# Moving operands of VectorE's large steps from SBUF to PSUM in a graph layer with gathers

**Profile.** One profiled execution on the slowest core, in us unless ns is written; L12 is line 12 of the kernel. 1 busy time (PEld: TensorE's weight loads), 2 busy tenths in 40 slices (PEclk: granted clock), 3 DMA queues, 4 the chain that ended last, 5 costly groups with the idle time before them and its releaser, 6 DMA issues.

```text
span 3388.9 us, 35329 instructions
## 1 busy us (share of the span) xinstructions
PE 2152.2 (64%) x10858; PEld 1631.7 (48%) x10858; DVE 1422.5 (42%) x3218; ACT 955.5 (28%) x2221; POOL 1656.6 (49%) x1705
## 2 busy tenths in 40 slices
PE   1146666667767775655456455564565557999998
PEld 0135545545445443433334333343343346999997
DVE  8512222334444443332333323333333335777777
ACT  5422222212222221111111111111111114656565
POOL 4566666565555555666566656666566630000000
PEclk9978888878778777777777777777767678999999
DMA  7633333233333333333333333333333322212221
GB/s 221 201 107 112 114 110 111 80 106 104 93 103 104 98 95 101 97 103 98 98 101 100 103 97 99 99 100 104 95 100 103 102 67 77 75 61 69 74 74 58
DMA packets 205189, 340.30 MB, mean 100 GB/s; under 512 B 33117, under 2 KB 151130, under 8 KB 205114
## 3 DMA queue, kind: packets, MB, share of 16 engines
q0 software_dynamic: 80160, 219.14, 22.1%
q1 hardware_dynamic: 124538, 119.81, 11.0%
q10 hardware_dynamic: 416, 0.39, 0.0%
HBM read 288.01 MB, written 51.20 MB: 100 GB/s over the span
## 4 chain that ended last, share of the span: by engine, by line
PE 43%; another core or an unknown queue 32%; issue 10%; ACT 7%; DVE 6%; DMA 1%; SPq 1%; ACTq 0%; POOL 0%; POOLq 0%; DVEq 0%
PE pd L1287 8%; PE pd L1091 6%; PE pa L1272 4%; PE pc L1272 4%; PE pa L1241 3%; PE pd L992 3%; PE pa L1240 3%; PE pd L1102 2%; PE pd L1084 2%; PE pc L1002 2%; PE pd L1131 1%; PE pc L1142 1%; PE pd L1105 1%; PE pd L1106 1%
## 5 line engine op out<-in xcount | busy, mean ns | idle before, releaser
L671 POOL DMA_INDIRECT ring<-xn_table,idxb x1661 | 1597.1, 962 | 1033.4 <-issue 613.9
L1241 PE MATMUL pa<-ring,ohh 128*128 128x257 f16 x1661 | 472.9, 306 | 76.4 <-issue 76.3
L1240 PE MATMUL pa<-ring,ohh 128*128 128x256 f16 x1661 | 470.3, 304 | 71.6 <-issue 60.8
L1084 PE MATMUL pd<-work,KS_s 128*128 128x256 f32 x196 | 106.8, 646 | 473.1 <-DVE work L1532 373.6
L1287 PE MATMUL pd<-parts 128*128 128x256 f32 (+1 forms) x1568 | 312.2, 282 | 1.8 <-DVE parts L1731 1.8
L1084 PEld LDWEIGHTS pd<-work,KS_s 128*128 128x128 f32 x196 | 49.3, 310 | 489.8 <-DVE work L1532 381.9
L1241 PEld LDWEIGHTS pa<-ring,ohh 128*128 128x128 f16 x1661 | 180.0, 108 | 202.0 <-issue 127.3
L1091 PE MATMUL pd<-mats,work 128*128 128x256 f32 x784 | 267.6, 474 | 1.9 <-issue 0.9
L1287 PEld LDWEIGHTS pd<-parts 128*128 128x128 f32 (+1 forms) x1568 | 253.1, 188 | 10.3 <-DVE parts L1731 2.4
L1488 DVE TENSOR_TENSOR ohh<-pc,edges 128x512 f16<-128x512 f32 (+1 forms) x307 | 214.3, 718 | 103.4 <-PE pa L1241 63.2
L765 ACT ACTIVATE ring<-pa 128x257 f32<-128x257 f32 x196 | 75.4, 385 | 611.9 <-remote 290.8
(11 more groups left out here) (205 smaller groups left out, 3782.5 us busy)
## 6 DMA issues: line engine op xcount, KB each, us to landing
ring<-xn_table,idxb POOLq DMA_INDIRECT x1661
yT<-in_x SPq DMA_DIRECT2D x48, 512.0 KB
xn_table<-ring SPq DMA_DIRECT2D x24, 512.0 KB, 5.5
x_rows<-work SPq DMA_DIRECT2D x48, 256.0 KB
y_rows<-work SPq DMA_DIRECT2D x48, 256.0 KB
work<-y_rows SPq DMA_DIRECT2D x24, 512.0 KB, 4.2
work<-x_rows SPq DMA_DIRECT2D x24, 512.0 KB, 3.6
out<-work SPq DMA_DIRECT2D x24, 512.0 KB, 3.1
```

The source lines that it names most:

```text
L671: pool.indirect_dma_start(out=msgs[:, k, 0:PARTS * D], out_offset=None, in_=xn_table[:, :], in_offset=bass.IndirectOffsetOnAxis(ap=idxb[:, ...
L1084: ins = mm(pd[:, 0, c * BN:(c + 1) * BN], KS_s[:, c, :], pq[:, c * BN:(c + 1) * BN], start=True, stop=True)
L1240: mm(pa[:, t % 2, 0:D], oh[:, slot, :], msgs[:, k, 0:D], start=begins, stop=False, skip_group_check=True)
L1241: ins = mm(pa[:, t % 2, 0:D + 1], oh[:, slot, :], msgs[:, k, D:2 * D + 1], start=False, stop=ends, skip_group_check=True)
```

**Old kernel.**

| | before |
|---|---|
| median of 3 runs | 3395.53 us |
| the profiled execution, time / span | 3390.39 us / 3388.9 us |
| mean granted TensorE clock | 0.808 of full |
| busy: TensorE matmul, VectorE, ScalarE, GpSimd | 64%, 42%, 28%, 49% |
| gather loads of GpSimd (L671) | 1661, mean 962 ns |
| GpSimd busy from 1600 to 2300 us | 433.77 us, 454 operations |
| VectorE, one reciprocal of 128x512 (L1540) | 3353 ns, 49 of them |
| ScalarE, one Relu of 128x512 from PSUM (L797) | 598 ns |

**Reference program.**

```python
xn = layernorm(x)                                   # x: 12500 x 256, 212500 edges sorted by dst
agg = segment_sum(xn[src], dst) / max(counts, 1)    # the gather
gnn = relu(agg @ W_l.T + b_l + xn @ W_r.T) + xn
q = elu(xn @ wq + bq) + 1                           # 8 heads of 32
k = elu(xn @ wk + bk) + 1
v = xn @ wv + bv
kv, k_sum = einsum('lhd,lhe->hde', k, v), sum(k)
mix = (q @ kv / (q . k_sum + 1e-6)) @ wo + bo
x = x + gnn + mix
y = layernorm(x)
x = x + layernorm(ffn(y) + y) * gamma + beta        # two chosen experts of eight
```

**Modification.** The large VectorE steps that read two operands from SBUF now read one from PSUM. The halves of strips are no longer added by VectorE: ScalarE writes scaled halves to a new tile `mixed`, and TensorE adds them while it turns the sums, by matmuls with the identity. VectorE adds the counts alone. The query bias, with one added, goes into the product by a matmul of one row, so that ScalarE makes one exponential (bias -1) in place of two exponentials and two biased copies, and the feature step reads the product from PSUM. The normaliser is made in place in PSUM, where the reciprocal also works. The row of numbers lies in bank 3 of `pd` for the early blocks, so both halves of the keys, and the turned sums of the early blocks, use bank 2. Some waits follow these buffers.

```diff
--- before.py
+++ after.py
@@ -127,7 +127,6 @@
         blo_b, gamma_b, beta_b = sb("blo_b", [P, 2 * D]), sb("gamma_b", [P, D]), sb("beta_b", [P, D])
         M_s, KS_s = sb("M_s", [P, C, D]), sb("KS_s", [P, C, P])
         Wr_s = sb("Wr_s", [P, C, NE])
-        bq_c, bq1_c = sb("bq_c", [P, C]), sb("bq1_c", [P, C])
         br_r = sb("br_r", [1, NE])
         ident, ones = sb("ident", [P, P]), sb("ones", [P, P])
         ones_h = sb("ones_h", [P, P], F16)
@@ -205,9 +204,11 @@
 
 
         xr0, xn2, xT2, pq, qb, aggS, rl, x1, yr = (work[:, n * 512:(n + 1) * 512] for n in range(9))
+        bq_r = qb[0:1, 0:D]
         XR1 = MSGS + KEPT * SW
         xr = [xr0, ring[:, XR1:XR1 + 2 * D]]
-        assert XR1 + 2 * D <= RING
+        mixed = ring[:, XR1 + 2 * D:XR1 + 4 * D].rearrange("p (g d) -> p g d", g=2)
+        assert XR1 + 4 * D <= RING
 
 
         late_at = [0, PART_WORDS]
@@ -310,6 +311,13 @@
 
             for m in range(XB):
                 eng.wait_ge(s[f"xn_stored{m}"], 16 * len(range(m, NQ + 1, XB)) + (16 * (len(TAILS) - 1) if m == NQ % XB else 0))
+
+        LOW, HIGH = slice(0, STRIP), slice(STRIP, P)
+
+        def other_halves(d, u):
+
+            halves = [(LOW, NS * u, 0), (HIGH, NS * u + 2, 0), (LOW, NS * u + 2, 1)]
+            return halves if is_int(d, NB - 1) else halves + [(HIGH, (NS * u + 4) % KEPT, 1)]
 
         def over_late(eng, body):
 
@@ -563,10 +571,8 @@
             edge_list(dst)
             for t, v in ((blo_b[:, 0:D], b_l), (blo_b[:, D:2 * D], bo), (gamma_b, gamma), (beta_b, beta)):
                 sp.dma_start(t[:, :], v.partition_broadcast(P)).then_inc(s["biases_loaded"], 16)
-            for t, v in ((bv_r, bv), (br_r, br)):
+            for t, v in ((bv_r, bv), (br_r, br), (bq_r, bq)):
                 sp.dma_start(t[:, :], v.rearrange("(a n) -> a n", a=1)).then_inc(s["biases_loaded"], 16)
-            sp.dma_start(bq_c[:, :], bq.rearrange("(c p) -> p c", p=P), allow_slow_non_contiguous=True)\
-                .then_inc(s["biases_loaded"], 16)
 
             for q in range(NQ + 1):
                 sp.wait_ge(s["xn_ready"], q + 1)
@@ -767,9 +773,13 @@
 
             def scale_sums(d, u):
                 act.wait_ge(s["cnt_rec"], d + 1)
+                wait(act, s["agg_made"], d)
                 for g in range(2):
                     own = strips[:, NS * u + 2 * g + 1, 0:D]
-                    ins = nc.scalar.activation(own, own, ACT.Copy, scale=cnts[:, g:g + 1])
+                    nc.scalar.activation(own, own, ACT.Copy, scale=cnts[:, g:g + 1])
+                for part, n, g in other_halves(d, u):
+                    ins = nc.scalar.activation(mixed[part, g, :], strips[part, n, 0:D], ACT.Copy,
+                                               scale=cnts[part, g:g + 1])
                 ins.then_inc(s["strips_scaled"], 1)
 
             def block_xnT(b):
@@ -783,13 +793,7 @@
                 act.wait_ge(s["q_made"], b + 1)
                 wait(act, s["qhat_made"], b)
                 wait(act, s["o_made"], b)
-                for c in range(C):
-                    nc.scalar.activation(pq[:, c * BN:(c + 1) * BN], pd[:, 1, c * BN:(c + 1) * BN], ACT.Exp,
-                                         bias=bq_c[:, c:c + 1])
-                for c in range(C):
-                    ins = nc.scalar.activation(qb[:, c * BN:(c + 1) * BN], pd[:, 1, c * BN:(c + 1) * BN],
-                                               ACT.Identity, bias=bq1_c[:, c:c + 1])
-                ins.then_inc(s["eq_made"], 1)
+                nc.scalar.activation(pq, pd[:, 1, :], ACT.Exp, bias=minus1[:, :]).then_inc(s["eq_made"], 1)
 
             def rectified(d):
                 act.wait_ge(s["o_made"], d + 1)
@@ -985,11 +989,12 @@
                     return
                 if pr == 0:
                     pe.wait_ge(s["xt_made"], kq + 1)
+                    wait(pe, s["agg_taken"], b if kq > KEYS_OF[b][0] else b - 1)
                 else:
-                    wait(pe, s["agg_taken"], b if kq > KEYS_OF[b][0] else b - 1)
+                    pe.wait_ge(s["kb_made"], 2 * kq + 1)
                 for t, n in key_tiles(kq, pr):
                     for c in range(C):
-                        ins = mm(pd[0:n, 2 + pr, (t % 2) * D:(t % 2 + 1) * D], xTb[kq % 2][:, c, t * P:t * P + n],
+                        ins = mm(pd[0:n, 2, (t % 2) * D:(t % 2 + 1) * D], xTb[kq % 2][:, c, t * P:t * P + n],
                                  wk_s[:, c, :], start=c == 0, stop=c == C - 1)
                 ins.then_inc(s["k_made"], 1)
 
@@ -1060,7 +1065,7 @@
 
             def turn_xn(d):
                 pe.wait_ge(s["xn2_ready"], d + 1)
-                wait(pe, s["nrm_eps"], d)
+                wait(pe, s["qhat_made"], d)
                 for h in range(2):
                     n = TAILS[h] if is_int(d, NB - 1) else P
                     for c in range(C):
@@ -1072,8 +1077,9 @@
                 pe.wait_ge(s["xt2_ready"], d + 1)
                 wait(pe, s["yt_ready"], d - 1)
                 for c in range(C):
-                    ins = mm(pd[:, 1, o * BN:(o + 1) * BN], wq_s[:, c, o * P:(o + 1) * P],
-                             xT2[:, c * BN:(c + 1) * BN], start=c == 0, stop=c == C - 1)
+                    mm(pd[:, 1, o * BN:(o + 1) * BN], wq_s[:, c, o * P:(o + 1) * P],
+                       xT2[:, c * BN:(c + 1) * BN], start=c == 0, stop=False)
+                ins = mm(pd[:, 1, o * BN:(o + 1) * BN], bq_r[0:1, o * P:(o + 1) * P], ones[0:1, :].unsqueeze(1).to_broadcast([1, 2, P]), start=False, stop=True)
                 if o == C - 1:
                     ins.then_inc(s["q_made"], 1)
 
@@ -1124,7 +1130,7 @@
             def turn_y(d):
                 pe.wait_ge(s["y_made"], d + 1)
                 if not is_int(d, NB - 1):
-                    pe.wait_ge(s["eq_made"], d + 2)
+                    pe.wait_ge(s["phq_made"], d + 2)
                 for h in range(2):
                     n = TAILS[h] if is_int(d, NB - 1) else P
                     for c in range(C):
@@ -1137,10 +1143,11 @@
 
                 pe.wait_ge(s["strips_scaled"], d + 1)
                 wait(pe, s["agg_taken"], d)
-                for g in range(2):
-                    for c in range(C):
-                        ins = nc.tensor.transpose(to[:, c * BN + g * P:c * BN + (g + 1) * P],
-                                                  strips[:, NS * u + 2 * g + 1, c * P:(c + 1) * P], ident[:, :])
+                for c in range(C):
+                    for g in range(2):
+                        o, at_c = to[:, c * BN + g * P:c * BN + (g + 1) * P], slice(c * P, (c + 1) * P)
+                        mm(o, strips[:, NS * u + 2 * g + 1, at_c], ident[:, :], start=True, stop=False)
+                        ins = mm(o, mixed[:, g, at_c], ident[:, :], start=False, stop=True)
                 ins.then_inc(s["agg_made"], 1)
 
             DENSE = {1: (mixed_product, 0, 1), 2: (mixed_product, 1, 1), 12: (neighbour_product, 0, 1),
@@ -1170,13 +1177,13 @@
                     o = j * (11 if len(KEYS_OF[b]) > 2 else 17)
                     if k == o:
                         turn_rows(kq)
-                    if k in (o + 3, o + 4):
-                        keys(kq, k - o - 3, b)
-                    if k in (o + 7, o + 8):
-                        add_keys(kq, k - o - 7)
+                    if k in (o + 3, o + 5):
+                        keys(kq, (k - o - 3) // 2, b)
+                    if k in (o + 7, o + 9):
+                        add_keys(kq, (k - o - 7) // 2)
                 if k == 10 and b > 0:
                     pe.wait_ge(s["kb_made"], 2 * KEYS_OF[b][0] + 2)
-                    turn_sums(b - 1, 1 - u, pd[:, 3, :])
+                    turn_sums(b - 1, 1 - u, pd[:, 2, :])
 
             def double_work(b, k, u):
 
@@ -1372,7 +1379,7 @@
                 if pr == 1 and q == NQ:
                     return
                 dve.wait_ge(s["k_made"], 2 * q + pr + 1)
-                V.tensor_tensor(pair(kb1[pr]), pair(pd[:, 2 + pr, :]), bc(b1k_b[:, :], 2), ALU.add)\
+                V.tensor_tensor(pair(kb1[pr]), pair(pd[:, 2, :]), bc(b1k_b[:, :], 2), ALU.add)\
                     .then_inc(s["kb_made"], 1)
 
             def feature(q, pr):
@@ -1426,7 +1433,7 @@
                     dve.wait_ge(s["wlr_turned"], 1)
                     V.tensor_copy(wlT[:, :, :], pair(pa[:, 0, :]))
                     V.tensor_copy(wrT[:, :, :], pair(pa[:, 1, :])).then_inc(s["wlr_taken"], 1)
-                    V.tensor_scalar(bq1_c[:, :], bq_c[:, :], 1.0, None, ALU.add)
+                    V.tensor_scalar(bq_r[:, :], bq_r[:, :], 1.0, None, ALU.add)
                     dve.wait_ge(s["raw_taken"], 2 * NG)
                     dve.wait_ge(s["raw_float"], 2)
                     V.tensor_scalar(inside[0], rel, 0.0, None, ALU.is_ge).then_inc(s["mask_step"], 1)
@@ -1457,7 +1464,9 @@
             dve.wait_ge(s["iota_float"], 1)
             dve.wait_ge(s["raw_taken"], 2 * NG)
             table_stored(dve)
```

(37 more changed lines are left out.)

**Effect.** New time over old: 1.012, so slower.

| | before | changed |
|---|---|---|
| median, 10 runs each | 3377.98 us | 3422.70 us |
| lowest to highest | 3354.96 to 3396.49 us | 3391.64 to 3443.21 us |
| ratio to before, 95% interval | | 1.012 [1.0078, 1.0163] |
| profiled execution, time / span | 3390.39 / 3388.9 us | 3402.44 / 3400.9 us |
| mean of one gather load | 962 ns | 948 ns |

The changed kernel is 1.2% slower, about 41 us, where 37 us (1.1%) faster was forecast. The ratio compares undisturbed runs alone, so it is not exactly that of the two medians.

A forecast was written before the change was run, and what follows sets the result against it. The gather stage was taken as GpSimd's load issue, 42.5 us of a late block's 52 us, plus mostly two gaps. Gains of 30 + 12 less 5 made 37 us, giving 3358 us, range 3300 to 3408.

The forecast's parts named there:

- ScalarE's shorter work before the row numbers: In 49 blocks, one activation replaces four, so row numbers and GpSimd come about 0.8 us earlier; 30 us gain counted.
- Loads of GpSimd fall back in length: Before the join of the strips, the lengthened gather load shortens by 0.38 us a block; 12 us gain counted.
- The charge of 5 us for the added work: Longer ScalarE scaling, eight short matmuls and the shared key bank, nearly offset by VectorE's lost join; 5 us loss.
- the strongest for a slower kernel: Scaling and added matmuls in the cycle releasing next gathers, 1 us a block unpaid: about 3440 us; slower had chance 0.13.

**Why the prediction was wrong.**

**The outcome.** The kernel became 1.2% slower, about 41 us. The change has three parts: the strips (ScalarE scales the halves, TensorE adds them), the queries (bias by matmul, one exponential, VectorE's operands in PSUM), and the keys with the row of numbers that VectorE's one-hot steps read. Two causes are shown. The row of numbers in PSUM costs 1.2%: with that single edit taken back the changed kernel measured 0.9999 [0.9971, 1.0026] of before in place of 1.012 [1.0078, 1.0163]. What it should then still have gained, 1.3% from the queries and 0.4% from the strips as each part measured alone, is lost where the two meet: together they measured 1.0004 [0.9971, 1.0037]. There the two one-row matmuls a block that add the query bias lie bare on the way to GpSimd's next row numbers; leaving them out of the changed kernel took it from 1.012 to 0.9846 [0.9783, 0.9909], about 92 us. How much of these 92 us came through the granted clock, 0.76 in place of 0.72 from 1400 to 2700 us, is not separated. Each ratio is to the kernel before as timed beside it, whose median was 3377.98 us beside the changed kernel and 3394.24 and 3397.66 us beside the other two; by the raw medians of the changed kernels the two differences are 22 us and 70 us.

**ScalarE's shorter work before the row numbers, 30 us: about right in size, wrong in place.** It was reckoned at 0.8 us earlier row numbers in each of 49 blocks. The single exponential took 0.69 us, against an estimate of 0.6 us, where the four activations before took 1.57 us from the first start to the last end (2006.21 to 2007.78 us). The query part alone measured 0.987, 44 us faster. But it won next to nothing in the late blocks: from 1400 to 2700 us GpSimd issued 844 loads against 842. It won in the blocks that carry the dense work of two: 339 loads against 316 from 740 to 1300 us. That its total came near the forecast is in part luck: it was won in another place.

**Loads of GpSimd fall back in length, 12 us: right as a duration, its worth in time not shown.** The mean load went from 962 to 948 ns, 23 us over 1661 loads, and the load beside the join of the strips from 1.33 to 0.94 us. A VectorE step with two SBUF operands appears to have held it: with the strips part alone, which takes that step away, the mean load from 1400 to 2700 us already fell from 958 to 948 ns. The Trainium skill, page "SBUF — State Buffer", section "SBUF: two separate sides", says that such a step and a GpSimd operation that reads SBUF shut each other out for a whole instruction. By that rule the traces agree, with the 0.39 us beside the join. What it was worth in time no run separates. GpSimd did not set the pace everywhere: in a late block of 52 us its 34 loads, 1.25 us apart, need 42.5 us, and the rest it waited for others. The gain of 0.4% of the strips part alone may hold it.

**The charge of 5 us for the added work: this step failed.** It covered ScalarE's longer scaling of the sums, the short matmuls that add the halves and the query bias, and the bank that the keys share, and treated them as nearly even with the join that VectorE lost. It counted eight matmuls more and three half strips; by the program it was six matmuls more a block (eight in place of four for the sums, and two for the bias) and four half strips. From VectorE's first join step to its copy of the turned sums it was 4.2 us before (2034.33 to 2038.53 us) and 8.0 us after (2047.60 to 2055.55 us); the four halves took 2.05 us. That longer way was indeed free, even a small gain, as the strips part alone showed with 0.996; in company it was not: with the strips part alone put back the changed kernel measured 0.9935 [0.9908, 0.9962] in place of 1.012. The bias matmuls were not free in the whole: 2.45 us of the 6.65 us from the first query product to the exponential, in a block where GpSimd stood idle for just that, and about 92 us over the kernel (1.9 us a block). In the query part alone they were mostly covered: in 22 of 27 late blocks TensorE's completion of the query products reached ScalarE over 3 us late in any case. They were not covered in all, and perhaps not free there either: the whole without them, with the 1.2% of the row taken off as well, would be about 0.973 (an estimate from the ratios), below the 0.983 that strips and queries alone multiply to. The forecast named this way as the strongest for a slower kernel, the added matmuls in the cycle that releases the next gathers, but at 0.13 gave it too little.

**The row of numbers: the step that was missing.** The change also moved the row of numbers that VectorE compares with in its one-hot steps from SBUF to PSUM, in the blocks up to about 740 us. The one-hot steps kept their length (695 ns from SBUF, 683 ns from PSUM, for 128x512), and the early loads became shorter: 979 ns on average before, 959 ns with the part on keys and row alone, from 187 to 600 us. Both speak for no change or a gain, and the prediction charged nothing. The timed runs give the cost in two pairs that differ by this edit alone: 1.0135 against 1.0017 without the other parts, and 1.012 against 0.9999 with them. The shared bank for the keys, which the forecast did count among its costs, showed none: with the row left in SBUF it measured 1.0017 [0.9991, 1.0043]. Why a one-hot step that leaves GpSimd alone makes the early stage slower stays open. What the traces show is more time that GpSimd waits, before it may load again, for TensorE to have used a batch of gathered rows, from 187 to 740 us: 78.0 us with the row in PSUM against 29.9 us with it in SBUF in the pair without the other parts. One trace in four with the row in PSUM, that of the changed kernel, does not show it (37.6 us). A run with the row in PSUM and the keys in two banks was not tried, as no bank was free for it.

**Adding the terms.** The sum took the parts as independent. Measured alone the three multiply to 0.996 x 0.987 x 1.0135 = 0.996; together they measured 1.012. The strips part by itself ends GpSimd's waits for ScalarE's row numbers (161.4 us to 7.3 us from 1400 to 2700 us) but brings others, so that all idle time falls only from 494.5 to 482.3 us; with the query part added it is 508.1 us, 99.3 us of it waits for row numbers. In loads issued against the kernel before, the query part alone stood 23 ahead from 740 to 1300 us and 2 ahead from 1400 to 2700 us, the strips part alone 12 behind and 22 ahead, and the two together 3 behind and 8 behind. So most of what the two lose by meeting is lost in the late blocks.

**What to carry to other kernels.**

Where a block has a steady cycle over four engines, a gain on one piece shows only if that piece is what the slowest engine is waiting for at that moment, and another part of the same change can move that moment; time the parts alone and in pairs before they are added. Charge each small added instruction by where it stands: the bias matmuls came with a part that gained 1.3% by itself, and cost about 92 us in the whole, where their 2.45 us a block lay bare. A shorter duration of an instruction, with the same count, is no gain until the idle time beside it is seen to stay the same. And one releaser's waits that vanish are no gain until the idle time under all releasers is seen to fall.

**What the runs showed of the hardware.**

Some of TensorE's completions reached the other engines up to 12.7 us after the modelled end of its matmuls, in stretches in which GpSimd issued gathers without a pause. In the kernel before, the last query product of one late block stands in the timeline here, at the clock's upper level (granted 1.00 from 1991 to 1994 us; in the changed kernel four such rows took 1.91 and 2.07 us at 0.50), and ScalarE's exponential, which waits for them and for nothing later, began at 2006.21 us:

```profile
1992.47 1.03 PE L1075 MATMUL pd<-work,mats 128*128 128x256 f32 x4
```

The trace's record of semaphore increments has that product's at 2006.19 us, together with two for used batches (2006.13 and 2006.28 us) whose matmuls ended near 1992.6 and 1994.4 us. GpSimd had run out of row numbers at 2003.3 us. From 1300 to 2700 us, 26 of the 27 records of the query products came over 3 us late, 11.4 us on average; in the expert stage, which has no gathers, the median of some 400 records of TensorE was 0.01 us. Not every product among the gathers is late: the records of the turned sums came 0.01 us late in the same blocks. With both the strips and the query part in, the query products were no longer late (0.01 us) and the neighbour products before them (5.2 us on average) were. The Trainium skill, page "Perfetto Trace Analysis", section "Tensor Engine Instruction (MATMUL, LD_WEIGHTS)", says that a matmul's profiled end is an estimate and that the update of its semaphore lies outside it. The trace agrees that the two differ; what holds an increment back for 12 us is not settled here. It is why the kernel before shows ScalarE waiting 14.99 us for "remote", and why work placed ahead of such a wait may be free.
